# A recommender tower on 8 cores: two pieces of the second layer's weights on ACT's queue at the start, and chunk 1's pairs issued ahead of chunk 2's rows

## The chip, the cores and the metric

The kernel runs on all 8 cores of one Trainium2 chip, one program with different data on each. A core has five engines that are told apart here: PE (TensorE, matrix products), DVE (VectorE), ACT (ScalarE), POOL (GpSimd) and SP (SyncE, which only issues transfers). Transfers run on the 16 DMA engines of the core; SP, ACT and POOL can each issue them, each on a queue of its own. The metric is the time of the slowest core in microseconds (us).

## The reference

The reference looks up 39 fields of 512 samples in 39 tables, 32 numbers for each. Three interaction layers follow. Each multiplies every field with every row of `hidden` (at first the fields themselves), element by element, and mixes the products with a weight matrix into 200 rows. Of layers 0 and 1 the first 100 rows become the next `hidden` and the other 100 go to the result; layer 2 gives all 200. The sums over the 32 numbers and a dense context then go through three small dense layers.

```python
e = jnp.stack([tbl_0[ids[:, 0]], tbl_1[ids[:, 1]], ...], axis=1)      # (512, 39, 32)
for i in range(3):
    z = jnp.einsum('bmd,bnd->bmnd', x, hidden).reshape(B, -1, D)
    cur = jax.nn.relu(jnp.einsum('bcd,co->bod', z, Ws[i]) + bs[i][None, :, None])
    hidden, direct = (cur[:, :100, :], cur[:, 100:, :])                # layers 0 and 1
    finals.append(direct)
h = jnp.concatenate([jnp.sum(jnp.concatenate(finals, axis=1), axis=-1), dense_ctx], axis=1)
h = jnp.maximum(h @ W_top1 + b_top1, 0.0)
h = jnp.maximum(h @ W_top2 + b_top2, 0.0)
y = h @ W_top3
```

## The kernel before

Each core takes 64 samples, in 8 chunks of 8 samples (256 columns: 8 samples by 32 numbers). A **pass** is one layer of one chunk. The order of the passes is fixed: layer 0 of chunks 0 to 7, then layer 1 of chunks 0 to 7, then layer 2. A pass is cut into **units** of up to 7 tiles of products. A layer 0 pass is one unit of 7 tiles (117 rows, 1792 columns), and for chunks 0 and 1 two units, of 4 and 3 tiles. A pass of layer 1 or 2 has five units (7, 6, 7, 6 and 5 tiles). The units are counted through: 0 and 1 are chunk 0, 2 and 3 chunk 1, 4 to 9 chunks 2 to 7, and 10 to 14 are layer 1 of chunk 0.

**One unit on the engines.** DVE multiplies (`make_products`, tile `z`, L582). ACT rounds the products to the short format that PE multiplies (`make_hi`, `z_hi`, L443). DVE takes the rest (`make_lo`, `z_lo`, L596). PE mixes `z_hi` with both halves of the weights, then `z_lo` with the high half (L662). At the end of a pass ACT copies half of the result (`copy_mix`, L450), DVE adds the other half (`add_main`, L602), and PE turns it (L677). The weights are split in the same way, in pieces as large as the units: `split_hi` on ACT (L436), `split_lo` on DVE (L549). Layer 1 has five pieces, of 1400, 1200, 1400, 1200 and 1000 columns. The table `SPLIT_BEHIND` says behind which unit a piece is split: before, pieces 0 to 4 of layer 1 behind units 8 to 12. DVE makes the products of unit k+1 ahead of the rest of unit k.

**How the data comes.** POOL gathers the table rows of chunk c in 3 transfers (L421), 24 in all. SP stores them in DRAM as `x_rows` (`store_x`, L288; for chunk 0 also L303). When that store has landed, SP reads them back in the layout of layer 0: `x_own` (L314) and `pairs` (L322), 936 KB a chunk, in `load_pairs`. For layer 1 SP loads `fields` (L342) and the hidden rows that ACT has stored (`hidden`, L332), in three parts. The weights' pieces come by `load_raw` (L263).

**What sets the order.** Every engine runs its list in order, and so does SP: what stands behind a wait waits too. SP's list before is: store 0, pairs 0, store 1, store 2, pairs 1, store 3, pairs 2, and so on to store 7, pairs 6, then piece 0 of layer 1, pairs 7, piece 1, and the first `fields` and `hidden` with pieces 2 to 4 between their parts. A store waits for its gathers, and pairs wait for their own store. ACT issues at the start only layer 0's weights and three small loads.

Of the kernel before, what the change touches and what calls it, by code (L numbers as in the profile page):

```python
# [24 lines left out]
BATCH, FIELDS, DIM = 512, 39, 32  # L25
HIDDEN, MIX = 100, 200
CONTEXT, TOP1, TOP2 = 16, 512, 256
P = 128
# [110 lines left out]
SPLIT_BEHIND = {FIRST_UNIT[PASS_OF[1, 0]] - 2 + n: FIRST_PIECE[1] + n for n in range(LAYER_PIECES)}  # L139
# [11 lines left out]
def tower(nc, table, context_t, ids, identity, w0, w0_mirror, w1, w2, biases,  # L151
          w_top1, b_top1, w_top2, b_top2, w_top3, out):

    with ExitStack() as whole:
# [105 lines left out]
        def load_raw(engine, n):  # L260
            layer, first, count = PIECES[n]
            source = (w0, w1, w2)[layer][rows_of(layer, first), first:first + count]
            engine.dma_start(piece_raw(n), source).then_inc(raw_loaded[n], 16)  # L263

        def load_mirror(engine, n):
            _, first, count = PIECES[n]
            engine.dma_start(mirror[0:PAIR_ROWS, first:first + count], w0_mirror[:, first:first + count]
                             ).then_inc(mirror_loaded[n], 16)

# [12 lines left out]
        def _(sp):  # L282
# [24 lines left out]

            def load_pairs(c):
                slot, p = c % PAIR_SLOTS, PASS_OF[0, c]
                if c >= PAIR_SLOTS:  # L310

                    sp.wait_ge(products_made, END_UNIT[PASS_OF[0, c - PAIR_SLOTS]])
                sp.wait_ge(x_stored[c], 16 * (2 if c else GATHERS))
                sp.dma_start(x_own[slot][0:PAIR_ROWS],  # L314
                             x_rows[c, 0:FIELDS, :].unsqueeze(1).to_broadcast([FIELDS, TURNS, CHUNK])
                             ).then_inc(pairs_loaded[slot][0], 16)
                for part, (start, count) in enumerate(units_of(p)):

                    first = x_rows[c, start:start + count, :]
                    partners = bass.AP(tensor=first.tensor, offset=first.offset,  # L320
                                       ap=[[CHUNK, FIELDS], [PARTNER_TILES * CHUNK, TURNS], [1, count * CHUNK]])
                    sp.dma_start(pairs[slot][0:PAIR_ROWS, start:start + count].rearrange("p i s -> p (i s)"), partners  # L322
                                 ).then_inc(pairs_loaded[slot][part], 16)
# [42 lines left out]
            load_pairs(0)  # L366
            store_x(1)
            for c in range(1, CHUNKS - 1):
                if c == 1:
                    store_x(2)  # L370
                load_pairs(c)
                if c + 2 < CHUNKS:
                    store_x(c + 2)
            load_raw(sp, FIRST_PIECE[1])
# [55 lines left out]
        def _(act):  # L430
# [69 lines left out]
            for n in range(W0_PIECES):  # L500
                split_hi(n)
# [288 lines left out]
```

## Time and profile before

| | us |
|---|---|
| median of 3 runs (404.6 to 405.02) | 404.81 |
| the profiled execution, its own time | 404.72 |
| its span, core 3, the slowest | 402.9 |
| span of the other cores | 397.3 to 402.0 |

The time of an execution is that of its slowest core and a little around its span: 1.8 us here. In the profile's rows, L582 is line 582 of the kernel. PE, DVE, ACT and POOL are busy times of the engines, PEld is PE's loading of operands; SPq and ACTq are the queues on which the two engines issue transfers, so their rows tell when a transfer was issued and not when it landed. A row's brackets give how long the engine had been idle ahead of it, and what ended that.

### The profile page before, as it was taken

The page shows a single profiled execution, that of the slowest core. Times are in us where ns is not written, and L with a number is a line of the kernel's source. Part 1 is how long each engine was busy: PE and PEld are TensorE (multiplying, and loading weights), DVE is VectorE, ACT ScalarE, POOL GpSimd, SP SyncE. Part 2 cuts the span into 40 slices and gives each one's busy share as a digit, 9 for nine tenths or more (in the row PEclk, how much of TensorE's full clock was granted, in tenths as well). Part 3 has the DMA queues.
Part 4 walks back from the last instruction along what each step waited for, and adds up shares of the span by engine and source line. Part 5 has one row for each costly group of instructions (what it writes and reads, how often), then busy time and mean ns, then how long its engine had stood idle before and what let it go on. Part 6 is the DMA issues. An engine that isn't in the chain of part 4 may idle for free.

```text
span 402.9 us, 5888 instructions; the slowest of 8 cores (397.3 to 402.9 us)
## 1 busy us (share of the span) xinstructions
PE 356.1 (88%) x2356; PEld 351.6 (87%) x2356; DVE 342.4 (85%) x234; ACT 217.8 (54%) x510; POOL 27.2 (7%) x29
## 2 busy tenths in 40 slices
PE   0065898688999999999999999999999999999982
PEld 0055898587999999999999999999999999999982
DVE  0332998799999999999999999999999999999620
ACT  1110557282666384747474656567675756666510
POOL 4786000000000000000000000000000000000000
PEclk9996699899999999999999999999999999999975
DMA  5477799997939786767767294986647382900000
GB/s 142 118 150 172 212 239 248 235 214 210 235 94 222 195 213 174 181 159 183 186 147 209 74 219 120 235 226 164 174 99 196 76 219 75 228 22 0 2 0 0
DMA packets 24067, 63.12 MB, mean 157 GB/s; under 512 B 7399, under 2 KB 12939, under 8 KB 23937
## 3 DMA queue, kind: packets, MB, share of 16 engines
q1 hardware_dynamic: 20725, 59.70, 57.8%
q10 hardware_dynamic: 2548, 2.74, 2.3%
q0 software_dynamic: 768, 0.32, 1.2%
q8 instruction: 18, 0.29, 0.3%
q14 instruction: 8, 0.07, 0.1%
HBM read 60.58 MB, written 2.17 MB: 156 GB/s over the span
## 4 chain that ended last, share of the span: by engine, by line
PE 72%; DMA 10%; DVE 7%; issue 4%; POOL 3%; SPq 3%; ACT 0%; DVEq 0%
PE mix L662 68%; DMA hidden<-hidden_rows 4%; DMA x_rows<-gathered 4%; POOL gathered L421 3%; DVE z_lo L596 3%; PE mix L677 2%; DVE z L582 1%; DVE w_split L549 1%; DMA gathered<-table,table_rows 1%; PE mix L708 1%; SPq L314 1%; DMA all_ids<-ids 1%; SPq L322 1%; SPq L288 1%; PE mix L684 0%
## 5 line engine op out<-in xcount | busy, mean ns | idle before, releaser
L662 PE MATMUL mix<-w_split,z_hi 126*128 126x400 f32 (+2 forms) x1104 | 223.8, 352 | 22.4 <-ACT z_hi L443 21.2
L662 PEld LDWEIGHTS mix<-w_split,z_hi 126*128 126x128 f32 (+2 forms) x1104 | 199.6, 192 | 22.9 <-issue 21.2
L443 ACT ACTIVATE z_hi<-z 126x1792 fp32r<-126x1792 f32 (+5 forms) x91 | 136.6, 1502 | 110.3 <-DVE z L582 94.8
L596 DVE TENSOR_TENSOR z_lo<-z,z_hi 126x1792 fp32r<-126x1792 f32 (+5 forms) x91 | 161.0, 1770 | 0.2 <-ACT z_hi L443 0.2
L662 PEld LDWEIGHTS mix<-w_split,z_lo 126*128 126x128 f32 (+2 forms) x1104 | 140.0, 196 | 13.8 <-DVE z_lo L596 9.6
L582 DVE TENSOR_TENSOR z<-fields,hidden 126x1792 f32<-126x1792 f32 (+3 forms) x81 | 144.7, 1787 | 8.3 <-PE mix L662 5.3
L662 PE MATMUL mix<-w_split,z_lo 126*128 126x200 f32 (+2 forms) x1104 | 141.5, 279 | 10.5 <-DVE z_lo L596 6.8
L488 ACT ACTIVATE mix<-mix,bias 100x32 f32<-100x32 f32 x176 | 45.0, 257 | 0.0
L450 ACT ACTIVATE copied<-mix 128x400 f32<-128x400 f32 x24 | 12.1, 505 | 45.3 <-PE mix L662 28.5
L488 ACT ACTIVATION_READ_ACCUMULATOR mix<-mix,bias 100x1 f32 x176 | 36.2, 206 | 0.0
L582 DVE TENSOR_TENSOR z<-pairs,x_own 117x1792 f32<-117x1792 f32 (+2 forms) x10 | 16.5, 1652 | 13.4 <-DMA pairs<-x_rows 13.4
L421 POOL DMA_INDIRECT gathered<-table,table_rows x24 | 26.7, 1114 | 6.5 <-issue 6.2
L602 DVE TENSOR_TENSOR copied<-mix,copied 128x400 f32<-128x400 f32 x24 | 13.6, 569 | 13.2 <-ACT copied L450 13.2
L677 PE MATMUL mix<-ident,copied 128*100 128x128 f32 x96 | 15.4, 285 | 5.9 <-DVE copied L602 5.9
L436 ACT ACTIVATE w_split<-w_raw 126x1400 fp32r<-126x1400 f32 (+4 forms) x12 | 13.9, 1155 | 9.3 <-issue 6.0
L549 DVE TENSOR_TENSOR w_split<-w_raw,w_split 126x1400 fp32r<-126x1400 f32 (+4 forms) x12 | 16.2, 1351 | 1.7 <-issue 0.9
L677 PEld LDWEIGHTS mix<-ident,copied 128*100 128x100 f32 x96 | 10.6, 133 | 6.2 <-issue 5.3
L454 ACT ACTIVATE activated<-mix,bias 100x256 f32<-100x256 f32 (+1 forms) x26 | 10.9, 456 | 1.3 <-PE mix L677 1.3
L544 DVE TENSOR_TENSOR w_raw<-w_raw,mirror 117x800 f32<-117x800 f32 (+1 forms) x2 | 1.8, 886 | 8.5 <-DMA mirror<-w_mirror 8.5
L708 PE MATMUL mix<-t,top 128*128 128x64 f32 x16 | 3.6, 421 | 0.0
L708 PEld LDWEIGHTS mix<-t,top 128*128 128x128 f32 x16 | 3.5, 333 | 0.0
L436 ACT ACT_TABLE_LOAD x1 | 1.3, 1283 | 4.0 <-issue 4.0
(21 smaller groups left out, 19.5 us busy)
## 6 DMA issues: line engine op xcount, KB each, us to landing
fields<-x_rows SPq DMA_DIRECT2D x16, 882.0 KB
fields<-x_rows SPq DMA_DIRECT2D x16, 756.0 KB
fields<-x_rows SPq DMA_DIRECT2D x16, 640.0 KB, 12.7
pairs<-x_rows SPq DMA_DIRECT2D x6, 819.0 KB
hidden<-hidden_rows SPq DMA_DIRECT2D x16, 252.0 KB
w_raw<-w SPq DMA_DIRECT2D x4, 689.1 KB
w_raw<-w SPq DMA_DIRECT2D x4, 590.6 KB
hidden<-hidden_rows SPq DMA_DIRECT2D x16, 128.0 KB, 11.0
```

The source lines that it names most:

```text
L421: pool.indirect_dma_start(out=gathered[0:GATHER, c, q, :], out_offset=None, in_=table, in_offset=bass.IndirectOffsetOnAxis(ap=table_rows[0 ...
L436: act.activation(piece_half(n, HI), piece_raw(n), ACT.Copy).then_inc(w_hi_made[n], 1)
L443: act.activation(z_hi[k % Z_SLOTS][area(k)], z[k % Z_SLOTS][area(k)], ACT.Copy).then_inc(hi_made, 1)
L450: act.activation(copied[:], mix[p % BANK_SLOTS][:, :, 0:MIX], ACT.Copy).then_inc(passes_copied, 1)
L488: last = act.activation(place, place, ACT.Relu, bias=bias[0:HIDDEN, layer, half:half + 1], accum_out=mixed[0:HIDDEN, part, CHUNK_BATCH * c ...
L549: dve.tensor_tensor(piece_half(n, LO), piece_raw(n), piece_half(n, HI).bitcast(F32), ALU.subtract).then_inc(w_lo_made[n], 1)
L582: dve.tensor_tensor(z[k % Z_SLOTS][rows, tiles], many, one.unsqueeze(1).to_broadcast([rows.stop, tiles.stop, CHUNK]), ALU.mult).then_inc(p ...
L596: dve.tensor_tensor(z_lo[k % Z_SLOTS][area(k)], z[k % Z_SLOTS][area(k)], z_hi[k % Z_SLOTS][area(k)].bitcast(F32), ALU.subtract).then_inc(l ...
L602: dve.tensor_tensor(copied[:], mix[p % BANK_SLOTS][:, :, MIX:2 * MIX], copied[:], ALU.add).then_inc(totals_made, 1)
L662: mm = pe.matmul(place[:, b, 0:len(halves) * MIX], part[k % Z_SLOTS][rows, i, P * b:P * (b + 1)], w[layer][rows, halves[0]:halves[-1] + 1, ...
L677: last = pe.transpose(turned(p)[:, b, P * half:P * (half + 1)], copied[:, b, HIDDEN * half:HIDDEN * (half + 1)], ident[:])
L708: mm = pe.matmul(t2_mix[h], top2[:, k, P * h:P * (h + 1)], t1[:, k], start=(k == 0), stop=(k == TOP1 // P - 1))
```

## The change

There are five edits.

- ACT's list gets `load_raw` of piece 0 of layer 1 behind its three small loads, and, behind the splits of layer 0, the pairs of chunk 0 and piece 1 of layer 1.
- SP's list loses these: it stores chunk 1 right behind chunk 0, and issues the pairs of chunk 1 ahead of the store of chunk 2. From chunk 2 on the order is as before.
- Pieces 0 and 1 are split behind units 1 and 2 (before: 8 and 9). Pieces 2, 3 and 4 are split behind units 11, 12 and 13 (before: 10, 11 and 12).
- At unit 1 DVE makes the rest (`make_lo`) and splits piece 0 ahead of the products of unit 2 (`LO_FIRST`).
- `load_raw` of layers 1 and 2 brings all 128 rows of a piece (before, 126 rows of pieces 0 to 3).

```diff
-SPLIT_BEHIND = {FIRST_UNIT[PASS_OF[1, 0]] - 2 + n: FIRST_PIECE[1] + n for n in range(LAYER_PIECES)}
+EARLY_PIECES = 2
+LO_FIRST = (END_UNIT[0] - 1,)
+SPLIT_BEHIND = {FIRST_UNIT[PASS_OF[1, 0]] - 1 + n: FIRST_PIECE[1] + n for n in range(EARLY_PIECES, LAYER_PIECES)}
+SPLIT_BEHIND |= {1 + n: FIRST_PIECE[1] + n for n in range(EARLY_PIECES)}
...
         def load_raw(engine, n):
             layer, first, count = PIECES[n]
-            source = (w0, w1, w2)[layer][rows_of(layer, first), first:first + count]
-            engine.dma_start(piece_raw(n), source).then_inc(raw_loaded[n], 16)
+            rows = rows_of(layer, first) if layer == 0 else slice(0, P)
+            engine.dma_start(raw[layer][rows, LO, first:first + count], (w0, w1, w2)[layer][rows, first:first + count]
+                             ).then_inc(raw_loaded[n], 16)
...
             store_x(0)
-            load_pairs(0)
             store_x(1)
-            for c in range(1, CHUNKS - 1):
-                if c == 1:
-                    store_x(2)
-                load_pairs(c)
-                if c + 2 < CHUNKS:
-                    store_x(c + 2)
-            load_raw(sp, FIRST_PIECE[1])
-            load_pairs(CHUNKS - 1)
-            load_raw(sp, FIRST_PIECE[1] + 1)
+            load_pairs(sp, 1)
+            store_x(2)
+            for c in range(2, CHUNKS):
+                if c + 1 < CHUNKS:
+                    store_x(c + 1)
+                load_pairs(sp, c)
             load_fields(0, 0, 0, UNIT, 0)
...
                 act.dma_start(tile, source).then_inc(small_loaded, 16)
+            load_raw(act, FIRST_PIECE[1])
             for n in range(W0_PIECES):
                 split_hi(n)
+            load_pairs(act, 0)
+            for n in range(1, EARLY_PIECES):
+                load_raw(act, FIRST_PIECE[1] + n)
...
             for k in range(len(UNITS)):
+                if k in LO_FIRST:
+                    make_lo(k)
+                    split_lo(SPLIT_BEHIND[k])
                 if k + 1 < len(UNITS):
                     make_products(k + 1)
-                make_lo(k)
+                if k not in LO_FIRST:
+                    make_lo(k)
...
-                if k in SPLIT_BEHIND:
+                if k in SPLIT_BEHIND and k not in LO_FIRST:
                     split_lo(SPLIT_BEHIND[k])
```

`load_pairs` is now outside SP's list and takes the engine as an argument; its body is the same.

SP's queue from the store of chunk 6 to the first transfers of layer 1 (`pairs1` is a buffer: there are 5, so that chunk 6 uses number 1 and chunk 7 number 2), before:

```order
L322 DMA pairs0<-x_rows 117x1x1792
L288 DMA x_rows<-gathered 104x3x32
L288 DMA x_rows<-gathered 104x2x32
L314 DMA x_own1<-x_rows 117x1x256
L322 DMA pairs1<-x_rows 117x1x1792
L263 DMA w1_raw<-w1 126x1400
L314 DMA x_own2<-x_rows 117x1x256
L322 DMA pairs2<-x_rows 117x1x1792
L263 DMA w1_raw<-w1 126x1200
L342 DMA fields0<-x_rows 126x1x1792
L332 DMA hidden0<-hidden_rows 126x1x512
```

and now:

```order
L292 DMA pairs0<-x_rows 117x1x1792
L313 DMA x_rows<-gathered 104x3x32
L313 DMA x_rows<-gathered 104x2x32
L284 DMA x_own1<-x_rows 117x1x256
L292 DMA pairs1<-x_rows 117x1x1792
L284 DMA x_own2<-x_rows 117x1x256
L292 DMA pairs2<-x_rows 117x1x1792
L350 DMA fields0<-x_rows 126x1x1792
L340 DMA hidden0<-hidden_rows 126x1x512
```

The two pieces of weights have gone from between chunk 6, chunk 7 and the first fields.

ACT's list at the start, before:

```order
L499 DMA top1_bias<-b_top1 128x4
L436 ACT_TABLE_LOAD
L436 ACTIVATE w0_split<-w0_raw 117x800
L436 ACTIVATE w0_split<-w0_raw 117x600
L443 ACTIVATE z_hi0<-z0 117x1024
L443 ACTIVATE z_hi1<-z1 117x768
L443 ACTIVATE z_hi2<-z2 117x1024
L450 ACTIVATE copied<-mix0 128x400
```

and now:

```order
L270 DMA w1_raw<-w1 128x1400
L440 ACT_TABLE_LOAD
L440 ACTIVATE w0_split<-w0_raw 117x800
L440 ACTIVATE w0_split<-w0_raw 117x600
L284 DMA x_own0<-x_rows 117x1x256
L292 DMA pairs0<-x_rows 117x1x1024
L292 DMA pairs0<-x_rows 117x1x768
L270 DMA w1_raw<-w1 128x1200
L447 ACTIVATE z_hi0<-z0 117x1024
L447 ACTIVATE z_hi1<-z1 117x768
L440 ACTIVATE w1_split<-w1_raw 126x1400
L447 ACTIVATE z_hi2<-z2 117x1024
```

Four loads and a split of weights (a second one follows behind `z_hi2`) are new on ACT there.

DVE's list from the products of chunk 0 to those of chunk 2, before:

```order
L582 TENSOR_TENSOR z1<-pairs0,x_own0 117x768
L596 TENSOR_TENSOR z_lo0<-z0,z_hi0 117x1024
L582 TENSOR_TENSOR z2<-pairs1,x_own1 117x1024
L596 TENSOR_TENSOR z_lo1<-z1,z_hi1 117x768
L582 TENSOR_TENSOR z0<-pairs1,x_own1 117x768
L596 TENSOR_TENSOR z_lo2<-z2,z_hi2 117x1024
L602 TENSOR_TENSOR copied<-mix0,copied 128x400
L582 TENSOR_TENSOR z1<-pairs2,x_own2 117x1792
```

and now:

```order
L590 TENSOR_TENSOR z1<-pairs0,x_own0 117x768
L604 TENSOR_TENSOR z_lo0<-z0,z_hi0 117x1024
L604 TENSOR_TENSOR z_lo1<-z1,z_hi1 117x768
L557 TENSOR_TENSOR w1_split<-w1_raw,w1_split 126x1400
L590 TENSOR_TENSOR z2<-pairs1,x_own1 117x1024
L590 TENSOR_TENSOR z0<-pairs1,x_own1 117x768
L604 TENSOR_TENSOR z_lo2<-z2,z_hi2 117x1024
L610 TENSOR_TENSOR copied<-mix0,copied 128x400
L557 TENSOR_TENSOR w1_split<-w1_raw,w1_split 126x1200
L590 TENSOR_TENSOR z1<-pairs2,x_own2 117x1792
```

The rest of unit 1 and the split of piece 0 stand ahead of chunk 1's products, and the split of piece 1 ahead of chunk 2's.

## Rows read from the trace of the kernel before

**Rows 1.** Spans of the cores, with the mean granted clock of TensorE.

```profile
core 0: 402.0 us, clock 0.964
...
core 3: 402.9 us, clock 0.961
...
core 7: 397.3 us, clock 0.969
```

**Rows 2.** Core 3 by stretches: length, busy time of each engine, clock, DMA share, GB/s.

```profile
8.00:10.00 2.00, 0.00 (x0) 0.00 (x0) 0.99 (x1) 0.51 (x1) 1.73 (x2) 1.00 0.35 55
10.00:12.00 2.00, 0.00 (x0) 0.00 (x0) 1.61 (x2) 0.36 (x1) 1.73 (x2) 1.00 0.28 40
12.00:14.00 2.00, 0.00 (x0) 0.00 (x0) 0.86 (x2) 0.70 (x1) 1.46 (x3) 1.00 0.05 7
20.00:22.00 2.00, 0.75 (x2) 0.78 (x3) 1.76 (x3) 1.79 (x2) 1.75 (x1) 1.00 0.19 26
54.00:74.00 20.00, 18.11 (x126) 17.44 (x124) 15.78 (x13) 11.51 (x16) 0.00 (x0) 1.00 0.94 232
74.00:96.00 22.00, 16.62 (x104) 15.85 (x105) 22.00 (x19) 12.34 (x14) 0.00 (x0) 0.92 0.92 231
102.00:200.00 98.00, 97.77 (x670) 97.34 (x670) 97.61 (x63) 58.61 (x121) 0.00 (x0) 1.00 0.71 183
```

**Rows 3.** Core 3, the chain that ended last: start, duration, what.

```profile
55.61 17.58 DMA hidden<-hidden_rows
...
77.98 1.31 DVE w_split L549
...
102.31 5.49 PE mix L662 x38
```

**Rows 4.** Core 3, DVE in order of time: start, duration, operation.

```profile
18.72 2.18 DVE L582 TENSOR_TENSOR z<-pairs,x_own 117x1024 f32<-117x1024 f32 x2 [5.09 <-DMA pairs<-x_rows]
...
28.83 1.23 DVE L582 TENSOR_TENSOR z<-pairs,x_own 117x1024 f32<-117x1024 f32 x1 [6.46 <-DMA pairs<-x_rows]
...
41.25 0.57 DVE L602 TENSOR_TENSOR copied<-mix,copied 128x400 f32<-128x400 f32 x1 [8.33 <-ACT copied L450]
41.74 2.02 DVE L582 TENSOR_TENSOR z<-pairs,x_own 117x1792 f32<-117x1792 f32 x1
...
64.54 2.02 DVE L582 TENSOR_TENSOR z<-pairs,x_own 117x1792 f32<-117x1792 f32 x1 [1.85 <-DMA pairs<-x_rows]
...
69.23 1.61 DVE L549 TENSOR_TENSOR w_split<-w_raw,w_split 126x1400 fp32r<-126x1400 f32 x1
73.21 2.03 DVE L582 TENSOR_TENSOR z<-fields,hidden 126x1792 f32<-126x1792 f32 x1 [2.38 <-DMA hidden<-hidden_rows]
```

**Rows 5.** Core 0, DVE in order of time.

```profile
41.99 2.02 DVE L582 TENSOR_TENSOR z<-pairs,x_own 117x1792 f32<-117x1792 f32 x1 [4.52 <-DMA pairs<-x_rows]
...
64.34 2.02 DVE L582 TENSOR_TENSOR z<-pairs,x_own 117x1792 f32<-117x1792 f32 x1 [2.53 <-DMA pairs<-x_rows]
...
71.92 2.03 DVE L582 TENSOR_TENSOR z<-fields,hidden 126x1792 f32<-126x1792 f32 x1 [1.29 <-DMA hidden<-hidden_rows]
```

**Rows 6.** Core 3, issues of pieces, first 110 us: KB each.

```profile
w_raw<-w SPq DMA_DIRECT2D x2, 689.1 KB
w_raw<-w SPq DMA_DIRECT2D x2, 590.6 KB
```

**Rows 7.** Core 3, SP's issues in order of time.

```profile
12.39 0.96 SPq L314 DMA_DIRECT2D x_own<-x_rows  x1
...
21.66 0.82 SPq L314 DMA_DIRECT2D x_own<-x_rows  x1
...
52.40 0.82 SPq L314 DMA_DIRECT2D x_own<-x_rows  x1
```

**Rows 8.** Core 3, ACT in order of time.

```profile
12.11 0.70 ACT L436 ACTIVATE w_split<-w_raw 117x600 fp32r<-117x600 f32 x1 [1.75 <-issue]
20.05 1.79 ACT L443 ACTIVATE z_hi<-z 117x1024 fp32r<-117x1024 f32 x2 [7.24 <-issue]
30.09 1.06 ACT L443 ACTIVATE z_hi<-z 117x1024 fp32r<-117x1024 f32 x1 [8.25 <-issue]
40.72 0.50 ACT L450 ACTIVATE copied<-mix 128x400 f32<-128x400 f32 x1 [9.57 <-remote]
```

**Rows 9.** Core 3, POOL's gathers, the group by tile.

```profile
L421 POOL DMA_INDIRECT gathered<-table,table_rows x24: 978/982/1748, 4.7 to 36.7; - x24
```

More of the change, by code:

```diff
@@ L268, in load_mirror, with load_pairs @@
                              ).then_inc(mirror_loaded[n], 16)
+        def load_pairs(engine, c):
+            slot, p = c % PAIR_SLOTS, PASS_OF[0, c]
+            if c >= PAIR_SLOTS:
+                engine.wait_ge(products_made, END_UNIT[PASS_OF[0, c - PAIR_SLOTS]])
+            engine.wait_ge(x_stored[c], 16 * (2 if c else GATHERS))
+            engine.dma_start(x_own[slot][0:PAIR_ROWS],
+                         x_rows[c, 0:FIELDS, :].unsqueeze(1).to_broadcast([FIELDS, TURNS, CHUNK])
+                         ).then_inc(pairs_loaded[slot][0], 16)
+            for part, (start, count) in enumerate(units_of(p)):
+                first = x_rows[c, start:start + count, :]
+                partners = bass.AP(tensor=first.tensor, offset=first.offset,
+                                   ap=[[CHUNK, FIELDS], [PARTNER_TILES * CHUNK, TURNS], [1, count * CHUNK]])
+                engine.dma_start(pairs[slot][0:PAIR_ROWS, start:start + count].rearrange("p i s -> p (i s)"), partners
+                             ).then_inc(pairs_loaded[slot][part], 16)
         def turned(p):
@@ L306, in store_x @@
                         store(q, 1, q * GATHER_FIELDS)
[L308 to L323, printed above, removed]
             def load_hidden(g, grid, part):
@@ L390, in _ @@
                 if layer == 0:
-                    load_pairs(c)
+                    load_pairs(sp, c)
                 else:
```

## The prediction

> **What bounds the kernel now.** I read the cores' spans first [rows 1]. Core 3 is the slowest with 402.9 us, and core 0 is close behind with 402.0. The profiled execution took 404.72, so 1.82 us lie around the span.
>
> The stretches of core 3 come next [rows 2]. From 102 to 200 us PE is busy 97.77 of 98.00, and the chain that ended last lies on PE from 102.31 on [rows 3]. Nothing that the change touches is there, so that part is a constant of about 300 us. The change can only move the point at which it begins. From 74 to 96 us DVE is busy 22.00 of 22.00 and PE 16.62, so DVE is the bound there: it makes the first layer 1 pass and splits weights. That stretch begins when the first `fields` and `hidden` have landed, at 73.21, after DVE was idle for 2.38 us [rows 4]; the chain shows 17.58 us of this transfer [rows 3]. From 54 to 74 us the DMA engines are 0.94 busy at 232 GB/s [rows 2]. So the end is set by what stands on SP's queue ahead of these fields, and then by DVE's list for five units.
>
> **The change part by part.**
>
> *The two pieces leave SP's queue.* They have 689.1 and 590.6 KB [rows 6], with KB of 1024 bytes 1.310 MB. At the 232 GB/s of this stretch that is 5.6 us. Both stood ahead of the first fields: without them the fields would land at 73.21 - 5.6 = 67.6. Piece 0 stood also ahead of chunk 7's pairs: 0.706 MB at 232 GB/s is 3.0 us, so these would land at 64.54 - 3.0 = 61.5. The pairs' issue doesn't prevent it: SP issued the first of them at 52.40 [rows 7].
>
> *Is DVE ready by then?* On core 3 DVE was idle for 1.85 us ahead of chunk 7's products, so it was free at 62.69. From their start at 64.54 to 70.83 (73.21 less 2.38) it did 6.29 us of work, of which the split of piece 0, from 69.23 to 70.83, is 1.60 and goes. That leaves 4.69 [rows 4]. DVE is then free for the fields at 62.69 + 4.69 = 67.38, just ahead of 67.6. On core 0 it was free at 64.34 - 2.53 = 61.81, and the same 4.69 gives 66.50, while its fields would land at 71.92 - 5.6 = 66.3 [rows 5]. So the DVE stretch begins 5.6 us earlier on core 3 and 5.4 on core 0. Both limits lie within 0.3 us of each other: a queue emptied still further would bring nothing.
>
> *The split of piece 1* lay in the stretch in which DVE is full, with 1.31 us on the chain [rows 3]. It goes too: another 1.3 us. Pieces 2 to 4 only move by one unit within the same stretch and cost nothing, since PE has over 5 us idle in it (16.62 of 22.00) [rows 2].
>
> *Where the splits go.* The two land between chunk 0 and chunk 2, with 1.6 and 1.3 us on DVE. Piece 0's is covered: DVE idles for 6.46 us ahead of chunk 1 [rows 4]. Piece 1's stands ahead of chunk 2's products. On core 0 it is covered by the 4.52 us that DVE waits for chunk 3 [rows 5]. On core 3 it isn't sure. There ACT was idle for 9.57 us ahead of a copy at 40.72 [rows 8] whose inputs the trace doesn't show to be late; DVE waited for that copy 8.33 us, and ran without a break from 41.25 to 62.69 [rows 4]. If this stall comes again, the split adds its 1.31 to the chain: free for chunk 7 at 64.00, for the fields at 68.69, and core 3 gains 4.5 instead of 5.6.
>
> *Chunk 1's pairs.* SP issued them at 21.66, behind the store of chunk 2 [rows 7]. Now they wait only for their own store, whose packets no longer stand behind chunk 0's pairs in the same queue. I put the gain at 1 to 2 us for chunk 1, and at zero for the end: DVE waits again for chunk 3 on core 0 (4.52 us) [rows 5], and that waits for its gathers, which are not touched. What is late next behind this stall is chunk 3. The rest of unit 1 ahead of chunk 1's products helps PE only, where PE has no work anyway.
>
> *What ACT takes over.* Its own splits of layer 0 end at 12.81, and it is idle for 7.24 us until 20.05 [rows 8]; the four issues fall in there. The pairs of chunk 0 were issued at 12.39 by SP [rows 7], and now at 12.8 or later. ACT's wait for their store holds up nothing else. The two splits on ACT stand in the 8.25 us of idle time and behind the products of unit 2 [rows 8].
>
> *The early traffic.* Piece 0 now comes when the DMA engines are 0.35, 0.28 and 0.05 busy (8 to 14 us), piece 1 around 20 us, where they are 0.19 busy [rows 2]. These holes hold 1.31, 1.43, 1.90 and 1.62 us, 6.3 together, against 5.6 of transfer. So there is room, but the gathers and the store of chunk 0 run in the same holes and are small and slow. For their delay the trace has no row. It is at least zero, and at most the pieces' own time: 3.0 for piece 0 on the gathers, again 3.0 on the store behind them, and 2.6 for piece 1 later, 8.6 in all. I take zero for the end, since chunk 0 and chunk 1 have slack (5.09 and 6.46 us of DVE idle [rows 4]) and POOL sets the pace of the later gathers with its 24 issues up to 36.7 us [rows 9]. The upper end stays for the range.
>
> In the Trainium skill, DMA: Bandwidth & Descriptors, Issuing engines are not separate DMA queues, it says that transfers issued from SP, ACT and POOL share the same 16 engines and interleave, and that another issuing engine saves only issue time. By this rule the move to ACT buys nothing; what the sum counts is that the bytes move from a stretch with a share of 0.94 into one with 0.05 to 0.35 [rows 2], and the rule leaves that alone.
>
> **The sum.** Gain on core 0: 5.4 + 1.3 = 6.7, span 395.3. On core 3: 5.6 + 1.3 = 6.9, or 4.5 + 1.3 = 5.8 if its stall comes again, span 396.0 or 397.1. I take 396.5 between the two, with 1.8 around it 398.3, and 0.1 more since the median lies 0.09 above the profiled execution: **398.4 us**.
>
> **The rivals.**
>
> *A: chunk 3 comes a little late.* Chunk 3's products on core 0 start at 41.99 with DVE waiting [rows 5], and from there to the fields the forecast has no slack: each us by which the early traffic delays that chunk costs one. A delay of 3 us (piece 0's time once) gives 401.4. For it: the store and the gathers are in one chain, and on core 3 DVE's list has no slack either. Against it: six us of idle DMA time before.
>
> *B: chunk 3 comes earlier,* since chunks 1 and 2 are out of the way sooner. Then DVE is free earlier, but the fields' 67.6 caps core 3's gain at 6.9; only a queue that runs faster than 232 GB/s gives more. With 2 us of that, 396.4.
>
> *C: the change doesn't do what it says.* The early pieces push all of the chain by what they free later, and the start of the DVE stretch stays where it is: a delay of 5.6 to 7, and 404 to 405.6, no difference.
>
> In the Trainium skill, DMA: Bandwidth & Descriptors, Queues, rings and completion order, each DMA engine is said to take turns between queues packet by packet. By that rule the gathers' and the store's small packets would each stand behind one of a weight piece, which speaks for A, C and D.
>
> *D: slower.* The same place, 8 to 28 us, but the full bound: piece 0 delays the gathers and again the store of chunk 0, piece 1 the gathers of chunk 3. That is 8.6 us on a chain without slack against a gain of 6.4: 404.8 + 2.2 = 407.0. It decides from a delay of chunk 3's products of 6.4 us, that is when core 0 starts them later than 48.4. Against it: POOL's issues pace the gathers, and each piece ends within 3 us.
>
> **How the numbers follow.** Forecast (397.2 to 400) 0.50, A (400 to 404) 0.23, B (under 397.2) 0.11, C 0.08, D 0.08. Within 0.2% (0.8 us) a measurement of this kernel can hardly tell a change from none. So faster 0.84, same 0.08, slower 0.08. The range goes from 396.0, which takes in B, to 402.3, which takes in the greater part of A; C and D stay outside.
>
> **What would show it.** In the profile of the changed kernel: the first products of layer 1 start on core 3 at 67.5 to 69 (before 73.21), on core 0 near 66.5; DVE's idle time ahead of chunk 7 falls under 0.5 us; the stretch from there to the chain's change to PE is 1.3 us shorter than 102.31 - 73.21 = 29.1; chunk 3's products start on core 0 near 42; the DMA engines are busy from 8 to 14 us. It is wrong if chunk 3 starts over 2 us later, if PE takes over from DVE before the fifth unit, or if the fields still land after 70.

## The result, and the profile after

| | median us | lowest to highest | ratio to before (95%) |
|---|---|---|---|
| before, 6 runs | 404.71 | 402.72 to 405.02 | |
| changed kernel, 6 runs | 399.45 | 397.36 to 401.25 | 0.9893 [0.9857, 0.9928] |
| changed kernel, run again beside the experiments | 399.18 | | 0.9912 [0.9885, 0.994] |

The change gains 1.1%. By the medians that is 5.3 us, and by the two ratios 3.6 and 4.3; the forecast had 6.4. Runs of over 414 us, in which one die runs at a lower clock, are left out of all comparisons. The profiled execution took 400.6 us. The head of its page and the line on its chain of waits, and last the same line of the page before:

```profile
span 398.8 us, 5888 instructions; the slowest of 8 cores (393.5 to 398.8 us)
...
PE 82%; DMA 7%; DVE 5%; issue 2%; POOL 1%; SPq 1%; ACT 0%; DVEq 0%; ACTq 0%
...
PE 72%; DMA 10%; DVE 7%; issue 4%; POOL 3%; SPq 3%; ACT 0%; DVEq 0%
```

The spans of the cores, against [rows 1]:

```profile
core 0: 397.6 us, clock 0.966
...
core 2: 398.8 us, clock 0.954
core 3: 396.8 us, clock 0.955
...
core 7: 398.0 us, clock 0.963
```

Core 3 went from 402.9 to 396.8, core 0 from 402.0 to 397.6, and core 7, from 397.3 to 398.0, gained nothing. The slowest core is now core 2, and 82% of its chain is PE (72% on core 3 before). So the cores did not move together, and one core's rows don't tell the result. Core 3 by stretches, in the columns of [rows 2]:

```profile
8.00:10.00 2.00, 0.00 (x0) 0.00 (x0) 0.99 (x1) 0.33 (x1) 1.68 (x2) 1.00 0.91 270
10.00:12.00 2.00, 0.00 (x0) 0.00 (x0) 1.42 (x2) 0.54 (x1) 1.73 (x2) 1.00 0.36 120
12.00:14.00 2.00, 0.00 (x0) 0.00 (x0) 1.05 (x2) 0.70 (x1) 1.46 (x3) 1.00 0.36 38
...
20.00:22.00 2.00, 0.00 (x0) 0.00 (x0) 0.24 (x1) 0.00 (x0) 1.53 (x2) 1.00 0.94 251
...
54.00:74.00 20.00, 20.00 (x127) 20.00 (x126) 18.86 (x16) 11.29 (x16) 0.00 (x0) 0.84 0.95 268
```

The pieces run where they were put: the DMA engines are 0.91 busy at 8 to 10 us (0.35 before) and 0.94 at 20 to 22 (0.19 before). From 10 to 14 us they are busy for 0.36 only. Further on, PE works 20.00 of 20.00 us from 54 to 74 at a mean granted clock of 0.84, where it had 18.11 at 1.00, and the DMA engines move 268 GB/s (232 before). DVE on core 3, in order of time, against [rows 4]:

```profile
21.76 1.23 DVE L590 TENSOR_TENSOR z<-pairs,x_own 117x1024 f32<-117x1024 f32 x1 [7.94 <-DMA pairs<-x_rows]
...
28.95 2.14 DVE L590 TENSOR_TENSOR z<-pairs,x_own 117x1024 f32<-117x1024 f32 x2 [0.22 <-DMA pairs<-x_rows]
...
38.49 2.02 DVE L590 TENSOR_TENSOR z<-pairs,x_own 117x1792 f32<-117x1792 f32 x1 [3.82 <-DMA pairs<-x_rows]
...
42.65 2.03 DVE L590 TENSOR_TENSOR z<-pairs,x_own 117x1792 f32<-117x1792 f32 x1 [1.27 <-DMA pairs<-x_rows]
...
61.01 2.02 DVE L590 TENSOR_TENSOR z<-pairs,x_own 117x1792 f32<-117x1792 f32 x1
...
65.43 0.58 DVE L610 TENSOR_TENSOR copied<-mix,copied 128x400 f32<-128x400 f32 x1 [0.47 <-ACT copied L454]
...
66.25 2.02 DVE L590 TENSOR_TENSOR z<-fields,hidden 126x1792 f32<-126x1792 f32 x1
```

On core 3 the first products of layer 1 stand at 66.25 (73.21 before). The 2.38 us of waiting for `hidden` is gone, and chunk 7's products (61.01) wait for nothing. Core 0 tells another story, against [rows 5]:

```profile
43.05 2.03 DVE L590 TENSOR_TENSOR z<-pairs,x_own 117x1792 f32<-117x1792 f32 x1 [1.24 <-DMA pairs<-x_rows]
...
59.86 2.03 DVE L590 TENSOR_TENSOR z<-pairs,x_own 117x1792 f32<-117x1792 f32 x1 [2.10 <-DMA pairs<-x_rows]
...
70.05 2.03 DVE L590 TENSOR_TENSOR z<-fields,hidden 126x1792 f32<-126x1792 f32 x1 [0.74 <-DMA hidden<-hidden_rows]
```

Its chunk 3 starts 1.06 us later than before, it still waits for pairs, now at 59.86, and the first `fields` products come at 70.05 instead of 71.92. That is 1.9 us, not 5.4: from chunk 3 to layer 1 core 0 still takes 27.00 us, 2.93 less than before. The means of the eight cores lie between the two. Each number is the start of one product instruction of DVE in the profiled execution, and the last column is how long DVE takes from chunk 3 to the first layer 1 products:

| mean of 8 cores, us | chunk 0 | chunk 1 | chunk 2 | chunk 3 | chunk 7 | layer 1 | chunk 3 to layer 1 |
|---|---|---|---|---|---|---|---|
| before | 19.78 | 28.76 | 35.46 | 40.76 | 62.96 | 70.87 | 30.11 |
| changed | 22.00 | 28.91 | 39.56 | 43.56 | 63.04 | 68.39 | 24.83 |
| changed, run again | 21.79 | 28.61 | 39.16 | 43.55 | 62.66 | 67.78 | 24.23 |

From chunk 3 to layer 1 the change takes out 30.11 - 24.83 = 5.28 us, nearly the forecast's 5.4 to 5.6. But chunk 3 itself comes 2.80 us later, and 5.28 - 2.80 leaves 2.48. From there to the third layer 1 pass (unit 20) the mean is 42.15 instead of 43.42, another 1.27. From that point to the end it is 285.92 against 285.54, 0.38 given back. Together 2.48 + 1.27 - 0.38 = 3.37 us on the mean core.

That chunk 2 and with it chunk 3 are late shows in SP's queue. Core 3, SP's issues in order of time, before, the store of chunk 3 and the first transfer of chunk 2's pairs:

```profile
24.35 0.94 SPq L288 DMA_DIRECT2D x_rows<-gathered  x2
25.33 0.90 SPq L314 DMA_DIRECT2D x_own<-x_rows  x1
```

and in the changed kernel:

```profile
11.24 0.83 SPq L328 DMA_DIRECT2D x_rows<-gathered  x2
12.31 3.07 SPq L313 DMA_DIRECT2D x_rows<-gathered  x3
16.65 0.96 SPq L284 DMA_DIRECT2D x_own<-x_rows  x1
...
19.34 9.71 SPq L313 DMA_DIRECT2D x_rows<-gathered  x4
30.75 0.82 SPq L284 DMA_DIRECT2D x_own<-x_rows  x1
```

Chunk 1's pairs are issued at 16.65, 5.0 us earlier than in [rows 7], and yet its products start no earlier (28.91 against 28.76 on the mean). ACT issues its own four transfers at the same time; core 3, ACT's queue:

```profile
14.74 0.94 ACTq L284 DMA_DIRECT2D x_own<-x_rows  x1
...
17.38 0.58 ACTq L270 DMA_DIRECT2D w_raw<-w  x1
```

So chunk 1's pairs now run beside chunk 0's pairs and piece 1, in the stretch in which the DMA engines are 0.94 busy. Chunk 2's pairs are issued only at 30.75 (25.33 before). On the mean of the eight cores that is 30.65 against 25.84. The chain of the slowest core, core 2, shows what SP waits for there:

```profile
21.21 9.66 DMA x_rows<-gathered
30.88 0.82 SPq L284
31.74 7.85 DMA pairs<-x_rows
...
42.56 7.72 PE mix L674 x34
...
55.37 4.72 PE mix L674 x28
60.61 4.72 PE mix L674 x28
```

The small store of `x_rows` takes 9.66 us. It stands behind chunk 1's pairs, with these and piece 1 on the DMA engines; the experiments below take the order and the pieces apart. From 42.56 to 75.7 us the chain lies on PE.

### The profile page after: what moved, and what is told of

Same layout as the page of the kernel before. It is cut to its first block, busy times and chain, and to the rows that moved or that the text cites. A ratio compares the mean times of both kernels' runs of the same rounds, so it can differ in the third digit from the quotient of the medians.

```text
span 398.8 us, 5888 instructions; the slowest of 8 cores (393.5 to 398.8 us)
## 1 busy us (share of the span) xinstructions
PE 355.2 (89%) x2356; PEld 351.9 (88%) x2356; DVE 343.2 (86%) x234; ACT 217.5 (55%) x510; POOL 27.4 (7%) x29
## 4 chain that ended last, share of the span: by engine, by line
PE 82%; DMA 7%; DVE 5%; issue 2%; POOL 1%; SPq 1%; ACT 0%; DVEq 0%; ACTq 0%
PE mix L674 77%; DMA x_rows<-gathered 3%; PE mix L689 3%; DVE z_lo L604 2%; DMA pairs<-x_rows 2%; POOL gathered L425 1%; DVE w_split L557 1%; DVE z L590 1%; PE mix L720 1%; DMA gathered<-table,table_rows 1%; DMA all_ids<-ids 1%; SPq L292 1%; PE top_mix L696 0%; SPq L284 0%; PE mix L696 0%
## 5 line engine op out<-in xcount | busy, mean ns | idle before, releaser
L674 PE MATMUL mix<-w_split,z_lo 126*128 126x200 f32 (+2 forms) x1104 | 140.0, 277 | 8.7 <-DVE z_lo L604 8.7
```

What stands on the lines that cost most here:

```text
L674: mm = pe.matmul(place[:, b, 0:len(halves) * MIX], part[k % Z_SLOTS][rows, i, P * b:P * (b + 1)], w[layer][rows, halves[0]:halves[-1] + 1, ...
```

## The experiments

All are edits of the changed kernel. Product starts are means of 8 cores as above. The experiments ran on four chips: `w_only`, `r_only`, `store2_first` and `both_at_once` on one; `after_again`, `split_late`, `rows126` and `store2_split_ahead` on another; `pairs0_only`, `pieces_behind_pairs0` and `products_first` on a third; `store2_products_first` on a fourth. (Each name is explained where its experiment is told.) Each ratio is to the kernel before on the same chip; its own product starts there were not profiled, so the starts are compared with those of the table above. The mean span is the mean of the eight cores' spans over the runs compared; it is given as its distance from that of the kernel before on the same chip, and it scatters less than the slowest core's time.

### The pieces alone, and the order alone

The first (`w_only`) leaves all pairs and stores in SP's order of before and moves only the weights, with their splits:

```diff
             store_x(0)
+            load_pairs(sp, 0)
             store_x(1)
-            load_pairs(sp, 1)
             store_x(2)
+            load_pairs(sp, 1)
...
-            load_pairs(act, 0)
```

> Only the weights' part of the change: pieces 0 and 1 on ACT's queue at the start with their splits behind units 1 and 2; the pairs of chunk 0 stay on SP and the store of chunk 2 stays ahead of chunk 1's pairs, as before. In the changed kernel chunk 2's products start at 38 to 40 us on six cores (before 34 to 36), chunk 3's about 2 us later than before. Theory Q (the order on SP's queue did that: the store of chunk 2 now stands behind chunk 1's pairs and landed at 30.5 instead of 22.5): here chunk 2's products are back at 34 to 36 us, layer 1 starts 1 to 2 us earlier than in the changed kernel, and the time is 397.5. Theory T (the early traffic of the weights did it): chunk 2 stays at 38 or later and the time is that of the changed kernel, 399.5, or above.

Measured: 399.05 us, 0.9905 [0.9875, 0.9935], the mean span 4.5 us less. Chunk 0 at 23.79, chunk 1 at 32.04, chunk 2 at 39.10, chunk 3 at 43.31, layer 1 at 67.78. Core 3, SP's first issue for chunk 2's pairs:

```profile
29.75 0.91 SPq L284 DMA_DIRECT2D x_own<-x_rows  x1
```

Chunk 2 is nearly as late as in the changed kernel (39.56), though the store of chunk 2 stands at its old place. So the early weights alone make it late, as theory T said, and theory Q missed with its 34 to 36. One thing more differs: ACT no longer waits for chunk 0's store ahead of piece 1 and issues that piece at 12.13 on core 3 instead of 17.38, and chunk 0 comes later still than in the changed kernel.

The second (`r_only`) leaves the weights and their splits as before, and keeps the new order of pairs and stores:

```diff
-LO_FIRST = (END_UNIT[0] - 1,)
+LO_FIRST = ()
...
-SPLIT_BEHIND |= {1 + n: FIRST_PIECE[1] + n for n in range(EARLY_PIECES)}
...
-            for c in range(2, CHUNKS):
-                if c + 1 < CHUNKS:
-                    store_x(c + 1)
+            for c in range(2, CHUNKS - 1):
+                store_x(c + 1)
                 load_pairs(sp, c)
+            load_raw(sp, FIRST_PIECE[1])
+            load_pairs(sp, CHUNKS - 1)
+            load_raw(sp, FIRST_PIECE[1] + 1)
...
-            load_raw(act, FIRST_PIECE[1])
...
-            for n in range(1, EARLY_PIECES):
-                load_raw(act, FIRST_PIECE[1] + n)
```

> Only the order's part: the pairs of chunk 0 on ACT's queue and chunk 1's pairs ahead of the store of chunk 2; the weights, their loads on SP's queue and their splits as before. Theory Q: chunk 2's products slip to 38 us or later, nothing is gained at the end, and the time is 405 to 407. Theory T: chunk 1 comes 1 to 2 us earlier than before (27 instead of 28.8), chunk 2 is not late, and the time is 404 to 404.7.

Measured: 404.86 us, 1.0047 [1.0022, 1.0072], the mean span 1.2 us more. Chunk 1 at 26.81, chunk 2 at 37.87, chunk 3 at 41.67, layer 1 at 71.67. Core 0, DVE in order of time:

```profile
27.47 1.23 DVE L588 TENSOR_TENSOR z<-pairs,x_own 117x1024 f32<-117x1024 f32 x1 [4.54 <-DMA pairs<-x_rows]
...
39.39 2.02 DVE L588 TENSOR_TENSOR z<-pairs,x_own 117x1792 f32<-117x1792 f32 x1
42.19 2.02 DVE L588 TENSOR_TENSOR z<-pairs,x_own 117x1792 f32<-117x1792 f32 x1
...
73.13 2.03 DVE L588 TENSOR_TENSOR z<-fields,hidden 126x1792 f32<-126x1792 f32 x1 [1.82 <-DMA hidden<-hidden_rows]
```

So the whole gain is the pieces'. The order does what it says when it is alone: chunk 1 comes 1.95 us earlier on the mean. But it costs: chunk 2 comes 2.4 us later, and the end is 0.5% later. At chunk 3, against 40.76, the pieces alone add 2.5 us, the order alone 0.9, both 2.8. Part of the order's share may be something else: in its profile ACT stands idle for 8.6 to 11.9 us ahead of chunk 0's copy on three cores, before on one (the last section has more on this); on the cores without it chunk 3 starts at 40.8 on the mean, before at 40.2. SP issues chunk 2's pairs at 25.84 on the mean before, at 29.27 with the pieces alone, at 28.73 with the order alone and at 30.65 with both, so each of the two holds that store up.

### The store of chunk 2 ahead of chunk 1's pairs again (`store2_first`)

```diff
-            load_pairs(sp, 1)
             store_x(2)
+            load_pairs(sp, 1)
```

> The changed kernel with one line moved back: the store of chunk 2 again ahead of chunk 1's pairs on SP; the pairs of chunk 0 stay on ACT. Theory Q: the store of chunk 2 lands near 23 us, chunk 2's products start at 34 to 36, and the time is 397.5 (1% under the changed kernel at most). Theory T: chunk 2 stays at 38 or later, 399.5.

Measured: 397.58 us, 0.9857 [0.9818, 0.9897], the mean span 5.6 us less. Chunk 1 at 30.77 (28.91 in the changed kernel), chunk 2 at 38.03 (39.56), chunk 3 at 42.09 (43.56), layer 1 at 66.52 (68.39). Core 3, SP's issues of the first transfer for chunks 1 and 2:

```profile
24.26 0.96 SPq L284 DMA_DIRECT2D x_own<-x_rows  x1
...
28.20 0.86 SPq L284 DMA_DIRECT2D x_own<-x_rows  x1
```

Chunk 1's pairs are issued 7.6 us later, chunk 2's 2.6 us earlier, and layer 1 follows chunk 2. The time is that of theory Q, but chunk 2 stays at 38.03 as theory T said: of its 4.1 us of delay the order takes back 1.5, and the rest stays with the early pieces.

### Chunk 0's pairs alone on ACT (`pairs0_only`)

This is the order experiment with one line exchanged, so that it leaves only chunk 0's pairs on ACT and store 1 ahead of them:

```diff
-            load_pairs(sp, 1)
             store_x(2)
+            load_pairs(sp, 1)
```

> Of the order's part only that the pairs of chunk 0 are issued by ACT; the store of chunk 2 stays ahead of chunk 1's pairs, and the weights stay as before. With chunk 1's pairs ahead as well the ratio was 1.0047. Theory Q (the loss comes from the store of chunk 2 standing behind chunk 1's pairs): here nothing is lost, 0.998 to 1.001, and chunk 2's products start at 33 to 36. Rival (the two queues that interleave chunk 0's pairs with chunk 1's store make the loss): 1.003 to 1.006 again.

Measured: 404.06 us, 1.0009 [0.9989, 1.003], the mean span 0.9 us more. Chunk 0 at 19.44, chunk 1 at 28.92, chunk 2 at 36.05, chunk 3 at 40.59. Core 3, SP's issues of the first transfer for chunk 2 with the stores ahead of it, first in the order experiment:

```profile
23.44 2.31 SPq L312 DMA_DIRECT2D x_rows<-gathered  x4
29.07 0.82 SPq L283 DMA_DIRECT2D x_own<-x_rows  x1
```

and here:

```profile
24.96 1.28 SPq L312 DMA_DIRECT2D x_rows<-gathered  x2
26.29 0.93 SPq L283 DMA_DIRECT2D x_own<-x_rows  x1
```

With the place of store 2 as the only difference, SP reaches chunk 2's pairs at 29.07 or at 26.29, and the kernel is at 1.0047 or at 1.0009. The first is slower than before by its interval, the second is not told from it. For chunk 2 that settles it: what makes it late in the order is store 2 behind chunk 1's pairs. For the end it does not, since the two intervals overlap and the mean spans, 1.2 and 0.9 us above before, hardly differ. That the loss at the end lies in store 2 is argued from chunk 2, and part of it may lie in chunk 0's pairs on ACT. No gain shows from those. In the Trainium skill, DMA: Bandwidth & Descriptors, Issuing engines are not separate DMA queues, it says that another issuing engine saves only issue time; the 1.0009 agrees.

With the early pieces in place it does count who issues chunk 0's pairs. `w_only` and `store2_first` ran on one chip and differ in that alone: with SP 0.9905, chunk 3 at 43.31 and a mean span 4.5 us under before, with ACT 0.9857, 42.09 and 5.6. The intervals overlap; the mean spans are 1.1 us apart, with a standard error of 0.3. ACT then issues piece 1 behind chunk 0's pairs and not ahead of them, on core 3 at 17.11 instead of 12.13. That this is the reason was not tested by itself.

### What the early pieces cost chunk 0

Both pieces at the very start (`both_at_once`):

```diff
-            load_raw(act, FIRST_PIECE[1])
+            for n in range(EARLY_PIECES):
+                load_raw(act, FIRST_PIECE[1] + n)
...
-            for n in range(1, EARLY_PIECES):
-                load_raw(act, FIRST_PIECE[1] + n)
```

> The changed kernel with piece 1 issued right behind piece 0 on ACT's queue, ahead of the splits of layer 0, so that both load from about 9 to 15 us and nothing of the weights competes from 20 us on. Theory T in the form that piece 1 competes with chunk 1's pairs at 20 to 28 us: chunk 1 comes 1 to 2 us earlier than 28.8, but the store and pairs of chunk 0 come another 1 to 2.6 us later (products at 23 to 25 instead of 22), and the time is within 1 us of 399.5. Theory Q: no change of chunk 2's 38 to 40, and the same 399.5.

Measured: 398.6 us, 0.9884 [0.985, 0.9919]. Chunk 0 at 22.84, chunk 3 at 43.19, layer 1 at 68.58. Another 0.84 us for chunk 0, and nothing that the end shows. Chunk 1, at 29.64, is not earlier, as theory T had it.

Neither piece until chunk 0's pairs are issued, on the kernel with store 2 first (`pieces_behind_pairs0`):

```diff
-            load_raw(act, FIRST_PIECE[1])
...
             load_pairs(act, 0)
-            for n in range(1, EARLY_PIECES):
+            for n in range(EARLY_PIECES):
                 load_raw(act, FIRST_PIECE[1] + n)
```

> The version with the store of chunk 2 first (0.9857), but with piece 0 too issued behind the pairs of chunk 0, so that no weights of layer 1 load from 9 to 12 us. Theory T (piece 0's load delays the gathers and the store of chunk 0, which took chunk 0's products from 18.7 to 21.2 us before to 21 to 22.5): chunk 0's products start at 18.7 to 21 again; 1.3 MB then compete with chunk 1, whose products start at 31 to 34. The time at the end: 0.984 to 0.988, since chunks 0 and 1 have slack. Rival (issuing chunk 0's pairs from ACT is what delays chunk 0): its products stay at 21 to 22.5.

Measured: 398.36 us, 0.9868 [0.9843, 0.9892]. Chunk 0 at 19.54, chunk 1 at 31.30, chunk 3 at 43.17, layer 1 at 67.35. Core 0, DVE's first products:

```profile
18.24 1.23 DVE L589 TENSOR_TENSOR z<-pairs,x_own 117x1024 f32<-117x1024 f32 x1 [5.89 <-DMA pairs<-x_rows]
```

Chunk 0 is back at the start it had before (19.78), so the 2.2 us were piece 0's: it ran where the DMA engines were 0.35 and 0.28 busy, and the gathers and stores there are small transfers that came later for it. On core 3 SP's first stores were issued at 11.24 with it, at 10.09 without. In the Trainium skill, DMA: Bandwidth & Descriptors, Queues, rings and completion order, a DMA engine takes turns between its queues packet by packet; this delay fits that, though no run here shows the turns themselves. But the delay doesn't go away, it moves: with the pieces behind chunk 0, chunk 1 comes at 31.30 (30.77 with piece 0 early) and chunk 3 at 43.17 (42.09).

### Where the second split goes

Pieces 0 and 1 loaded early, but split at their old places (`split_late`):

```diff
-SPLIT_BEHIND |= {1 + n: FIRST_PIECE[1] + n for n in range(EARLY_PIECES)}
+SPLIT_BEHIND |= {FIRST_UNIT[PASS_OF[1, 0]] - 2 + n: FIRST_PIECE[1] + n for n in range(EARLY_PIECES)}
...
                     make_lo(k)
-                    split_lo(SPLIT_BEHIND[k])
```

> The changed kernel with the splits of pieces 0 and 1 back behind units 8 and 9; their loads stay early, and the rest of unit 1 stays ahead of unit 2's products. Left over is the queue's part of the gain. Theory D (DVE's list is the bound from chunk 3 on, as the prediction's sum has it): both splits are on the path again, 1.6 + 1.3 us, so the time is 2.3 to 2.9 us over the changed kernel (ratio 0.995 to 0.997). Rival F (the first fields are the bound): piece 0's split lies in the wait for the fields and only piece 1's 1.3 us come back, or less, since chunk 2's products start 1.3 us earlier: 0.5 to 1.3 us over it (0.990 to 0.993).

Measured: 400.01 us, 0.993 [0.9903, 0.9957], the mean span 2.3 us less (3.7 less in the changed kernel run beside it). Core 3, DVE in order of time:

```profile
67.45 1.60 DVE L557 TENSOR_TENSOR w_split<-w_raw,w_split 126x1400 fp32r<-126x1400 f32 x1
68.97 2.02 DVE L590 TENSOR_TENSOR z<-fields,hidden 126x1792 f32<-126x1792 f32 x1
...
73.66 1.39 DVE L557 TENSOR_TENSOR w_split<-w_raw,w_split 126x1200 fp32r<-126x1200 f32 x1
```

From the first layer 1 products to unit 20 the mean is 43.33 again (43.42 before, 42.01 in the changed kernel run beside it). That is the split of piece 1, 1.3 us. Chunk 3 comes 0.9 us earlier (42.69 against 43.55), since the split no longer stands ahead of it, and pays for part of piece 0's split ahead of layer 1: that starts at 67.82, against 67.78. The time is what rival F had forecast, but not for its reason: DVE is busy right up to layer 1's first products (within 0.1 us on every core), as theory D said, and D missed since it left out the earlier chunk 3.

The same question on the kernel with store 2 first (`store2_split_ahead`): piece 1's split ahead of `add_main` instead of behind it, so that DVE does it while it waits for ACT's copy:

```diff
+                if k in SPLIT_BEHIND and k not in LO_FIRST and k == 2:
+                    split_lo(SPLIT_BEHIND[k])
                 if ends_pass(k - 1):
...
-                if k in SPLIT_BEHIND and k not in LO_FIRST:
+                if k in SPLIT_BEHIND and k not in LO_FIRST and k != 2:
```

> A version meant to be better: the store of chunk 2 ahead of chunk 1's pairs (0.9857 before, against 0.9893 of the changed kernel), and DVE splits piece 1 ahead of adding up chunk 0's result instead of behind it. On cores on which ACT stalls ahead of that copy until about 40 us, DVE waits for the copy, so that the split goes from the chain into the wait: 1.3 us off their chunk 2 (41.3 to 41.6 instead of 42.5 to 42.9). On cores without the stall nothing changes. Theory Q with the stall: ratio 0.983 to 0.986. If the stall's cores don't set the time: 0.9857 as without it.

Measured: 396.7 us, 0.9871 [0.9827, 0.9916]. Chunk 2 at 36.80 (38.03), chunk 3 at 41.36 (42.09), layer 1 at 66.44 (66.52). The cover is better, but layer 1 hardly starts earlier, and the ratio misses the 0.983 to 0.986 that were expected.

### Two details of the change

The rest of unit 1 and the split of piece 0 behind the products of unit 2 (`products_first`), and with it the same on the kernel with store 2 first (`store2_products_first`, with `store_x(2)` and `load_pairs(sp, 1)` exchanged as above):

```diff
-                if k in LO_FIRST:
-                    make_lo(k)
-                    split_lo(SPLIT_BEHIND[k])
                 if k + 1 < len(UNITS):
                     make_products(k + 1)
-                if k not in LO_FIRST:
-                    make_lo(k)
+                make_lo(k)
...
-                if k in SPLIT_BEHIND and k not in LO_FIRST:
+                if k in SPLIT_BEHIND:
```

> The changed kernel without the edit at unit 1: DVE makes the products of unit 2 ahead of the rest of unit 1 and of piece 0's split, as the list goes everywhere else. Theory: the rest of unit 1 then waits for chunk 1's pairs (at 28 to 29 us), PE's second half of unit 1 with it, and the split of piece 0 (1.6 us) lands behind unit 2's products, where chunks 2 and 3 still have 4 to 6 us of waiting behind them. Nothing at the end, 0.989 to 0.993. Rival (there is no slack between chunk 1 and chunk 3 on the slowest cores, with ACT's stall until 40 us): it costs up to 1.6 us, 0.993 to 0.996.

Measured: 398.54 us, 0.9871 [0.9838, 0.9905].

> The two edits together that each gave a lower ratio than the changed kernel (0.9893 and 0.9912): the store of chunk 2 ahead of chunk 1's pairs (0.9857), and the products of unit 2 ahead of the rest of unit 1 (0.9871). If each is worth what it showed and they add, 0.982 to 0.984. If the second was only scatter, it stays at 0.985 to 0.988. Where ACT stalls until 40 us the first products of layer 1 start at 68 us in either case, so a run with such a core can't fall under some 396 us of the profiled kind.

Measured: 398.55 us, 0.9889 [0.9854, 0.9925]. Together the two edits bring nothing that either alone doesn't, so the lower ratio of the first is no proof of a gain. Nor does any run show that the edit at unit 1 is worth something.

And 126 rows of each piece instead of 128 (`rows126`):

```diff
-            rows = rows_of(layer, first) if layer == 0 else slice(0, P)
+            rows = rows_of(layer, first)
```

> The changed kernel with the weights' loads of layers 1 and 2 back to the 126 rows that the units use, instead of 128. Theory N: the two rows are nothing, within 0.5 us of the changed kernel. Rival K: the loads of 128 rows go through faster (by the Trainium skill, DMA: Bandwidth & Descriptors, Why a DMA increments its semaphore by 16 and not by 1, a transfer is spread over the largest number of DMA engines up to 16 that divides its partitions: 16 for 128 rows, 14 for 126). Then the early piece 0 lands later than 11.6 to 12.1 us by about a seventh of its transfer, 0.3 to 0.5 us, chunk 0 with it, and the later pieces too; the time is 0.3 to 1 us over.

Measured: 398.96 us, 0.9908 [0.9887, 0.993]. The changed kernel, run beside it:

> The changed kernel itself, so that it stands beside the others of this group on one chip. The ratio to the kernel before was 0.9893. Expected by both theories: 0.987 to 0.992. It is the zero for the three others.

Measured: 399.18 us, 0.9912 [0.9885, 0.994]. The two rows change nothing that intervals of 1 us either way can show.

The four kernels with store 2 first have ratios of 0.9857, 0.9871, 0.9868 and 0.9889, mean 0.9871. The four with the changed kernel's order there (itself in two sets of runs, 126 rows, products first) have 0.9893, 0.9912, 0.9908 and 0.9871, mean 0.9896. That points to a quarter of a per cent for store 2 first, about 1 us, but the intervals overlap. The mean spans say the same more sharply: 5.6, 5.1, 5.0 and 4.6 us under before with store 2 first, and 3.7, 4.0 and 4.2 in the kernels with the changed order that ran beside a kernel before. So store 2 first is very likely better, by about 1 us; how much of it the single edit gives stays open, since three of the four carry another edit too.

## Why the prediction was right or wrong

**The pieces leave SP's queue: right.** From chunk 3 to layer 1 the mean core needs 5.28 us less, and every kernel with the early pieces has this stretch at 23.8 to 25.4 us, the two without at 30.0 and 30.75. On core 0, the one that the forecast rests on, the stretch lost only 2.93 us of the 5.4: DVE waits there for the pairs of chunk 6 (2.10 us) and for `hidden` (0.74), so the queue was still the limit on that core.

**DVE's list as the second limit: right on some cores.** Its work alone sets a floor there. On core 0 of the kernel with both pieces at the start, DVE hardly waits from chunk 2's products on:

```profile
42.51 2.02 DVE L589 TENSOR_TENSOR z<-pairs,x_own 117x1792 f32<-117x1792 f32 x1
...
45.31 2.02 DVE L589 TENSOR_TENSOR z<-pairs,x_own 117x1792 f32<-117x1792 f32 x1
...
68.47 2.02 DVE L589 TENSOR_TENSOR z<-fields,hidden 126x1792 f32<-126x1792 f32 x1
```

That is 68.47 - 45.31 = 23.16 us from chunk 3, and core 1 of the changed kernel's second profile comes down to 69.67 - 46.93 = 22.74. The changed kernel's mean of 24.83 is about 2 above it. With so little left, a chunk 3 that comes late is paid nearly in full. On the slowest core, core 2, it was neither DVE nor the queue: from 42.56 to 75.7 us its chain lies on PE. The forecast had no term for that.

**The split of piece 1, 1.3 us: right,** 1.27 on the mean in the profile and 1.3 again when it was undone. The early split of piece 1 on DVE had a price too that I left at zero outside the ACT stall: 0.9 us at chunk 3, by the profile in which both splits were undone.

**The early traffic: this term failed.** I gave bounds of 0 and 8.6 us and took zero for the end, "since chunk 0 and chunk 1 have slack". They had, and chunk 1 still starts at 28.9. The delay went past that slack: the pieces alone bring chunk 3 2.5 us later (with their splits), on a chain without slack. Rival A, a chunk 3 that is 3 us late, is what happened on the mean core (2.8), though A's time of 401.4 is not; and the forecast's own line of failure, "over 2 us later", was crossed; core 0, the one that I had named, shows 1.06 only.

**Chunk 1's pairs, "1 to 2 us for chunk 1" and zero for the end: the term failed in its end.** With the pieces in place chunk 1 gains nothing; without them it gains 1.95. And the end is not zero: the whole order alone is a loss, 1.0047, and with the pieces in place putting store 2 back points to a gain of 1 us. I had counted what the pairs were freed of, and not what they were moved ahead of: store 2 now stands behind them. "That waits for its gathers, which are not touched" was true of the gathers and wrong as a reason, since on core 2 the chain goes through the store and SP's order.

**The ACT stall** was priced as a maybe for one core, at 1.3 us. It came on cores 4 and 7 (last section); those start layer 1 at 69.78 and 68.82, against a mean of 68.39. Cores 0 and 1, without it, start layer 1 later still, at 70.05 and 70.95.

**The signs that were named.** Core 3 at 66.25 was earlier than "67.5 to 69", core 0 at 70.05 later than "near 66.5"; no idle time ahead of chunk 7 on either, as forecast; the DMA engines busy from 8 to 10 us, but for 0.36 only from 10 to 14. The stretch from there to the chain's change to PE, at 94.93 on core 3, is 28.7 us and so 0.4 shorter, not 1.3, on the one core for which it was named. Two of the three signs of being wrong came up: chunk 3 is 2.8 us later on the mean, and the fields' products start after 70 on cores 0 and 1. The third, PE taking over from DVE before the fifth unit of layer 1, did not; PE was the limit earlier, in layer 0 of cores 2 and 3.

**The sum, and luck.** The sum had 5.5 + 1.3 = 6.8 us where the mean core has 3.37. With the 2.80 us of chunk 3 put in, the same sum gives 4.0 us and, as an estimate, 404.8 - 4.0 = 400.8. The measured 399.45 lies between that and the forecast: the time is that of the slowest of eight cores, which differs from run to run, and it fell by 3.6 to 5.3 us, more than the mean core of the profiled execution. The forecast has no term for this, so that the number came closer than the sum deserved is luck. The 398.4 is 0.9842 of 404.81, just below the interval of the result: direction and the main mechanism, the weights off SP's queue, held, and the gain of 6.4 was a fifth too large against the medians' 5.3 and by half against the ratio's 4.3.

## What to carry to other kernels

Before a transfer is moved ahead, list what stands behind its new place on that queue: here the small store that the next chunk waits for seems to be worth more than the large load that was late. Idle DMA time ahead of a chain of small gathers and stores isn't free; put the large load there only for a gain that outlasts what it costs (2 to 3 us here). And price a stall's removal by the next limit on every core, not on the slowest one alone: with eight cores the slowest changes, so read the mean of all cores too.

## What the hardware showed unexpectedly

ACT sometimes stands idle for 3.5 to 10.5 us ahead of the copy of chunk 0, though the trace doesn't show its inputs to be late, as in [rows 8]. In the changed kernel, core 4:

```profile
40.30 0.50 ACT L454 ACTIVATE copied<-mix 128x400 f32<-128x400 f32 x1 [7.71 <-remote]
```

Core 7 has 7.54 us ahead of 40.55. Such an idle time is on 25 of the 112 core profiles of this case (14 profiled executions), on 1 to 3 cores of each, and not always the same. 23 of the 25 end between 38.4 and 40.7 us, whatever was moved ahead of them. Four more idle times of 3.8 to 11.9 us at this place are put down to PE in the trace and are not counted here. What ends it is open. It matters more now than before: a core with it and with the split of piece 1 behind the copy mostly starts chunk 2 at 42.3 to 43.0 us, and then runs near DVE's floor.

PE can become the limit where it was none. Core 2 of the changed kernel by stretches:

```profile
36.00:40.00 4.00, 0.00 (x0) 0.00 (x0) 0.38 (x1) 0.00 (x0) 1.96 (x2) 0.78 0.86 261
40.00:42.00 2.00, 0.00 (x0) 0.00 (x0) 2.00 (x2) 0.32 (x1) 0.00 (x0) 0.50 0.78 227
42.00:46.00 4.00, 3.44 (x12) 3.42 (x13) 2.75 (x3) 2.79 (x5) 0.00 (x0) 0.50 0.71 159
...
62.00:66.00 4.00, 4.00 (x28) 4.00 (x27) 4.00 (x4) 1.58 (x4) 0.00 (x0) 0.81 0.98 240
```

The granted clock is at its lower level (0.50 of full, 1.2 GHz) from 40 to 46, after PE had stood idle from 36 to 42 for want of chunk 2, and its mean is 0.81 at 62 to 66, with PE never idle. A layer 0 pass takes 60.61 - 55.37 = 5.24 us there, where DVE's list takes 4.63 or less (23.16 over five units); on core 3, at a mean of 0.84, DVE waits 0.47 us for a copy. From chunk 3 to layer 1 it costs at most 24.08 - 22.74 = 1.3 us on core 2 (its chunk 3 at 43.76, layer 1 at 67.84). The 0.81 lies between the two levels of the clock, and it belongs to one die: from 54 to 66 us cores 0 to 3 have means of 0.82 to 0.88, cores 4 to 7 have 1.00, and all eight had waited for chunk 2 and been at 0.50. In the changed kernel's second profile all eight have 1.00 there. So the wait for chunk 2 doesn't explain it; what sets it off is open.
